# Causal mask of the maximum pass: from VectorE's add-and-max to an identity matmul on TensorE

**Profile.** One profiled execution on the slowest core, in us unless ns is written; L12 is line 12 of the kernel. 1 busy time (PEld: TensorE's weight loads), 2 busy tenths in 40 slices (PEclk: granted clock), 3 DMA queues, 4 the chain that ended last, 5 costly groups with the idle time before them and its releaser, 6 DMA issues. The chain is left out here.

```text
span 3440.7 us, 44483 instructions
## 1 busy us (share of the span) xinstructions
PE 2872.7 (83%) x15561; PEld 1771.2 (51%) x15561; DVE 1910.7 (56%) x5455; ACT 1261.5 (37%) x2117; POOL 714.7 (21%) x1101
## 2 busy tenths in 40 slices
PE   3899999999999999426888876589898998989877
PEld 1344444444444444225676765366565656656554
DVE  2767667676767677374656655452534435253442
ACT  1465666566565656412222220113223131322311
POOL 5031323233232411100111121020302203030211
PEclk8799999999999999757898888789999999999998
DMA  3242425151605140231232222110101101010000
GB/s 119 71 130 63 137 63 152 48 164 36 179 35 165 51 137 3 75 120 51 87 110 86 74 74 86 56 41 1 52 12 40 52 1 52 0 52 12 13 25 13
DMA packets 172169, 235.41 MB, mean 68 GB/s; under 512 B 17117, under 2 KB 138873, under 8 KB 165762
## 3 DMA queue, kind: packets, MB, share of 16 engines
q1 hardware_dynamic: 172002, 233.27, 21.9%
HBM read 131.74 MB, written 101.50 MB: 68 GB/s over the span
## 5 line engine op out<-in xcount | busy, mean ns | idle before, releaser
L942 ACT ACTIVATE pt<-ps 128x1024 f32<-128x1024 f32 (+3 forms) x768 | 600.5, 811 | 306.7 <-PE ps L857 207.0
L769 DVE CUSTOM_DVE_ANT_0 masked<-ps,mask_q 128x128 bf16<-128x128 f32 (+3 forms) x1024 | 472.8, 484 | 241.5 <-PE ps L835 238.5
L835 PE MATMUL ps<-sk,sq 96*128 96x512 bf16 (+3 forms) x1536 | 432.5, 340 | 58.9 <-DMA sk<-scratch_stacks 28.0
L854 PE MATMUL ps<-sq,sk 99*128 99x512 bf16 (+3 forms) x1536 | 406.1, 333 | 34.7 <-ACT pt L942 26.4
L773 DVE TENSOR_REDUCE mx<-ps 128x1 f32<-128x512 f32 x512 | 351.9, 687 | 116.6 <-PE ps L835 116.3
L873 PE MATMUL ps<-pt,val 128*32 128x512 f32 (+3 forms) x3072 | 329.8, 502 | 2.5 <-ACT yt L950 2.5
L835 PEld LDWEIGHTS ps<-sk,sq 96*128 96x128 bf16 x1536 | 134.1, 97 | 378.8 <-issue 102.3
L1948 PE MATMUL ps<-eht,w_fc 128*128 128x512 f32 x512 | 249.6, 635 | 9.4 <-ACT eht L1999 9.4
L854 PEld LDWEIGHTS ps<-sq,sk 99*128 99x128 bf16 x1536 | 149.1, 99 | 182.4 <-ACT pt L942 78.7
L1960 PE MATMUL ps<-w_fc,eyb 128*128 128x256 f32 x1024 | 228.7, 381 | 15.5 <-ACT eyb L2007 15.5
L1960 PEld LDWEIGHTS ps<-w_fc,eyb 128*128 128x128 f32 x1024 | 193.2, 190 | 53.7 <-ACT eyb L2007 24.4
(11 more groups left out here) (294 smaller groups left out, 4872.7 us busy)
## 6 DMA issues: line engine op xcount, KB each, us to landing
scratch_stacks<-part SPq DMA_DIRECT2D x32, 768.0 KB, 3.7
sq<-scratch_stacks SPq DMA_DIRECT2D x32, 768.0 KB, 8.7
sk<-scratch_stacks SPq DMA_DIRECT2D x32, 768.0 KB, 10.0
scratch_stacks<-part SPq DMA_DIRECT2D x32, 512.0 KB, 4.9
x<-in_L_attn_x SPq DMA_DIRECT2D x8, 1024.0 KB, 14.5
scratch_stacks<-part SPq DMA_DIRECT2D x32, 256.0 KB, 5.7
xr<-in_L_attn_x SPq DMA_DIRECT2D x8, 1024.0 KB, 6.2
scratch_x<-xr SPq DMA_DIRECT2D x8, 1024.0 KB, 10.2
```

The lines of the kernel that those rows point to most:

```text
L769: nc.vector.tensor_tensor_reduce(mem["masked"][:, slot, 0:n], ps[:, RING[slot], 0:n], mem["mask_q"][:, BANK - n:BANK], 1.0, -3e38, ALU.add ...
L835: nc.tensor.matmul(ps[:, bank, 0:n], sq[0:ROWS, h, i * P:(i + 1) * P], sk[0:ROWS, h, half * BANK:half * BANK + n], start=True, stop=True)\
L854: last = nc.tensor.matmul(ps[:, bank, 0:n], sk[0:ROWS_M, h, j * P:(j + 1) * P], sq[0:ROWS_M, h, q0:q0 + n], start=True, stop=not diag)
L942: nc.scalar.activation(pt[:, u % 3, 2 * pair:2 * pair + 2, 0:n], ps[:, bank:bank + 2, 0:n], ACT.Exp, scale=SCALE).then_inc(e["exp_done"], 1)
```

**Old kernel.**

| what | value |
|---|---|
| time, median of three runs | 3438.31 us (3435.1 to 3444.17) |
| the profiled execution: its own time | 3442.68 us |
| the profiled execution: span | 3440.7 us |
| busy over the span: TensorE / VectorE / ScalarE / GpSimd | 2872.7 / 1910.7 / 1261.5 / 714.7 us |
| masked maxima on VectorE (L769) | x1024, 472.8 us busy |
| plain maxima on VectorE (L773) | x512, 351.9 us busy |
| score matmuls of the maximum pass (L835) | x1536, 432.5 us busy |
| identity matmuls of the second pass (L857) | x1024, 206.7 us busy |

**Task.**

```python
def _L0_attn_ref(x, W_attn, b_attn, W_proj, b_proj):
    ...
    att = jnp.einsum('bhqd,bhkd->bhqk', q, k) * (1.0 / math.sqrt(hd))
    causal = jnp.tril(jnp.ones((T, T), dtype=bool))
    att = jnp.where(causal[None, None, :, :], att, -jnp.inf)
    att = jax.nn.softmax(att, axis=-1)
    y = jnp.einsum('bhqk,bhkd->bhqd', att, v)
    ...
x = x + _layernorm(_L0_attn_ref(_layernorm(x, axis=-1), ...), axis=-1)
```

**Patch.** The score matmul of a `max` step that holds the diagonal no longer closes its accumulation; a second matmul, of the identity with a mask of 128 x 128 in bf16, adds the mask to the last 128 columns in PSUM. VectorE then takes a plain maximum in every `max` step. The tiles `mask_q` and `masked` go, `mask_qk` comes.

```diff
@@ setup_attention
-        iota_i = mem["xnt"][:, 0, :].bitcast(I32)
+        iota_i = m.sb("iota_i", [P, T], I32)
...
-                nc.gpsimd.affine_select(out=mem["mask_q"][:, BANK - P:BANK], in_=w["zeros32"][:, :],
-                                        compare_op=ALU.is_ge, fill=NEG, base=0, pattern=[[-1, P]],
-                                        channel_multiplier=1)
+                nc.gpsimd.affine_select(out=w["mask_qk"][:, :], in_=w["zeros16"][:, :], compare_op=ALU.is_ge,
+                                        fill=NEG, base=0, pattern=[[-1, P]], channel_multiplier=1)
...
-                nc.vector.memset(mem["mask_q"][:, 0:BANK - P], 0.0)
@@ attention_loop
-            "mask_q": m.sb("mask_q", [P, BANK]), "masked": m.sb("masked", [P, len(RING), BANK], BF16),
@@ attention_all, vector
-                    if (i * P) // BANK == half:
-                        nc.vector.tensor_tensor_reduce(mem["masked"][:, slot, 0:n], ps[:, RING[slot], 0:n],
-                                                       mem["mask_q"][:, BANK - n:BANK], 1.0, -3e38, ALU.add, ALU.max,
-                                                       accum_out=mx[:, hh, i, half:half + 1]).then_inc(taken[slot], 1)
-                    else:
-                        nc.vector.reduce_max(mx[:, hh, i, half:half + 1], ps[:, RING[slot], 0:n], AX.X)\
-                            .then_inc(taken[slot], 1)
+                    nc.vector.reduce_max(mx[:, hh, i, half:half + 1], ps[:, RING[slot], 0:n], AX.X)\
+                        .then_inc(taken[slot], 1)
@@ attention_all, tensor
-                    nc.tensor.matmul(ps[:, bank, 0:n], sq[0:ROWS, h, i * P:(i + 1) * P],
-                                     sk[0:ROWS, h, half * BANK:half * BANK + n], start=True, stop=True)\
-                        .then_inc(filled[slot], 1)
+                    diag = (i * P) // BANK == half
+                    last = nc.tensor.matmul(ps[:, bank, 0:n], sq[0:ROWS, h, i * P:(i + 1) * P],
+                                            sk[0:ROWS, h, half * BANK:half * BANK + n], start=True, stop=not diag)
+                    if diag:
+                        last = nc.tensor.matmul(ps[:, bank, n - P:n], w["ident16"][:, :], w["mask_qk"][:, :],
+                                                start=False, stop=True)
+                    last.then_inc(filled[slot], 1)
```

More of the change, by code:

```diff
@@ L395 @@
 TABLES = {
-    "ident": ([P, P], F32), "ident16": ([P, P], BF16), "mask_kq": ([P, P], BF16),
+    "ident": ([P, P], F32), "ident16": ([P, P], BF16), "mask_qk": ([P, P], BF16), "mask_kq": ([P, P], BF16),
     "zeros16": ([P, P], BF16), "zeros32": ([P, P], F32), "mask_f32": ([P, P], F32),
```

**After the run.** Run time went up by 0.71%.

The kernel became slower, by about half of what was forecast: 3460.24 us (median of five runs, 3458.06 to 3461.39) against 3435.1 us (3428.04 to 3444.17) of the kernel before in the same series. The ratio is 1.0071, with a 95% interval of 1.0052 to 1.0089, so some 25 us against the 50 us forecast. The profiled execution took 3461.23 us.

The account below looks back on a forecast made before the run. The prediction took TensorE to bound the attention: about 58 us for 1024 added matmuls, less about 8 us falling into idle time, leaves about 50 us; 3438 + 50 = 3488 us, 8 times in 10 between 3460 and 3506 us.

Parts of the forecast that it names:

- VectorE's change gives nothing back: Maximum pass: masked maximum 684 ns, plain 687 ns over 512 columns, so banks come free no sooner; nothing offsets the added matmuls.
- a reason given for it: Maxima in the attention: VectorE already waits for TensorE's scores, so a quicker VectorE would only wait longer for them.
- The price of one matmul: Added matmul in 1024 maximum steps: 0.057 us each, read off the second pass's starts, about 58 us in all.
- The term for what falls into idle time: Attention: about 8 us of added matmuls fall into TensorE's idle 10 to 12 us per 200, above all first batch.
- TensorE bounds the attention: Attention: TensorE busy 190.05 and 187.75 us in two stretches of 200 us, VectorE only 140.99 and 131.51 us.
- The strongest way to the other side: Attention: added matmuls all fall into TensorE's some 75 us of waits; about 3440 us; chance of within 0.3% was 0.05.

**Why the prediction was right in direction and wrong in size.**

The measured slowdown is 25 us (ratio 1.0071, 1.0052 to 1.0089), half of the 50 us forecast. Its cause is the added TensorE matmul: alone, with VectorE's old operation kept, it cost 30 us, while the plain maxima alone left the time as it was (ratio 0.9996, 0.9979 to 1.0013). It is small because only about 28 us of the matmuls' 61 us lengthen the attention; the rest falls into waits of TensorE that its busy time does not show. That 3460.24 us still touches the lower end of the forecast's 3460 to 3506 us is luck and supports no step of the working.

The places below are sorted by unit. The maximum pass and the second pass run interleaved, and a set of 4 heads has 12 units, each one `exp` step of the second pass with the `max` steps beside it. What a place paid comes from the starts of the same matmuls in the two traces, laid side by side; it can be read to about 3 us.

- **That VectorE's change gives nothing back held; a reason given for it did not.** I took the equal durations, 687 and 684 ns over 512 columns, as equal times to a free bank. The distances between the starts of maxima that follow each other say nearly the same: about 605 ns with the mask, 597 ns without, and the run with the plain maxima alone confirms it. But I also wrote that a quicker VectorE would only wait longer for the same scores. With every maximum cut to the last 128 columns, and no matmul added, the kernel took 3384.82 us, 51 us less than before: there VectorE, by when it returns a bank, does set the time.
- **The price of one matmul held.** I read 0.057 us from the distance between starts in the second pass, where the duration said 0.22 us. Where nothing waits the added matmul lengthens that distance by 60 ns, and where four are added in a row, they take 0.23 us together, 57 ns each. So 1024 are worth 61 us at 60 ns, against 58 us in the sum. The granted clock was 0.98 to 0.99 in the two stretches of 200 us and 1.00 from 700 to 703 us, where the four in a row stand: the 2.4 GHz level. The Trainium skill, TensorE: Matmul & The Clock Gate, section "Wait — 56ns, not 53.3ns?", states 55.6 ns from start to start for 128 columns at that level. The trace agrees: within the rows of four, 2023 of 3072 distances are 55 ns.
- **The term for what falls into idle time failed.** I took away "about 8 us for what falls into TensorE's idle 10 to 12 us of each 200". Measured, the absorbed part is 34 us (61.4 - 27.6). The mistake was to take idle time, 200 us less the busy time, for all the room there is. A matmul's duration in this profile, 0.22 us for 128 columns, is about four times the 0.06 us after which the next may start, so a wait of 0.16 us between two matmuls leaves no idle time at all. Nor do the matmuls that are absorbed stand "above all in the first batch", ahead of the second pass: only 40 of the 1024 stand there, worth 2.4 us. The weight loads' waits named the causes: before the change 158.8 us for a bank that VectorE had not returned and 77.2 us for ScalarE's exponentials, after it 88.2 and 71.1 us. They do not give the amount, since 55 us of that fall lie where the matmul was paid nearly in full.
- **That TensorE bounds the attention is true of a part only.** In the second half of each set, units 5 to 10 of 12, the matmul was paid at 84% (23.0 of 27.5 us). In units 2 to 4 TensorE waits for VectorE to return a bank, and it paid 2.4 of 16.7 us (4.2 us against the kernel with plain maxima and no added matmul); with maxima cut to 128 columns, so that banks came back early, it paid 12.9 of 16.7 us in the same units. That is shown by experiment. At the turn from set to set, units 11, 0 and 1, it paid 4.2 of 14.8 us. There the weight loads of the second pass waited less after the change, for ScalarE's exponentials 21.3 us in place of 25.9 and for the round trip of the maxima through memory 7.4 us in place of 13.7; no run took these waits away, so that part is read from the traces and not isolated.
- **The strongest way to the other side**, that all of it falls into waits, was half right in its mechanism: 34 of 61 us did. I had sized those waits at 75 us, again from busy time.

The Trainium skill, Perfetto Trace Analysis, section "Identifying the Most-Contended Engine", says that the busy share of matmuls is not a good measure of how close TensorE is to its roofline, because matmuls are pipelined. The trace agrees that busy time misleads: 1024 matmuls worth 61 us raised it by 39 us (2872.7 to 2911.5 us) and lengthened the attention by 28 us.

**What to carry to other kernels.**

Price an added matmul by the distance between starts. Before saying that TensorE is full, ask what those distances exceed the shortest distance between the same two kinds of matmul, and let the waits of the weight loads name the cause; idle time is only what is left of a wait after the modelled end of the matmul ahead of it. Don't take a wait list's total for room: with maxima over 128 columns and no added matmul the waits for banks fell by 133 us and the time by 51 us. Sort the steps of a loop by what each waits for, since the same matmul costs nearly its full price in one unit and little in the next. When an experiment's total doesn't decide, compare the aligned traces place by place, and lay a run without the effect beside them to see how far such a table can be trusted.

**What the runs showed of the hardware that was not expected.**

- An accumulating matmul onto the 128 columns that the matmul just ahead of it wrote did not stall: the added matmul started 0.06 us after a score matmul of 128 columns, and with four in a row onto the same columns most starts were 55 ns apart.
- Adding a mask, writing the masked tile and reading the accumulator back cost VectorE next to nothing over a plain maximum: about 605 against 597 ns from start to start at 512 columns, although the read of the accumulator has a row of its own of 83 ns. The instruction count, 1025 fewer, was no measure of the time.
